# A third long-tile attention head turned by DMA, with the attention products cut into single block pairs

### What does this kernel compute?

```python
q = q * cos + rotate_half(q) * sin
k = k * cos + rotate_half(k) * sin
scores = einsum('bhqd,bhkd->bhqk', q, k) * DH ** -0.5
scores = where(iq >= ik - 128, scores, -inf)
attn = softmax(scores)
out = einsum('bhqk,bhkd->bhqd', attn, v)
x = layernorm(x + out @ Wo.T)
gate, up = split(x @ w_gu.T)            # w_gu, w_down: fp4 with fp16 scales
y = (silu(gate) * up) @ w_down.T
x = layernorm(x + y / sqrt(mean(y * y) + 1e-6))
```

### What does the change do?

Head 2 of the first 32 units is also turned by a DMA transpose, into a new double-buffered tile `Td2`, issued in the slot after the unit's last row has been started. TensorE then transposes head 3 alone, and a group holds four block pairs where it held two pairs of two heads, so there are half as many transposes and about half as many copies from PSUM. The products of a group are no longer one block of instructions in the order: `pieces` yields one entry for each block pair, and each is placed by itself between the score chunks. Products of head 2 stand in the second half of a unit. The row of head 2 is padded to an even number of blocks, as those of heads 0 and 1 were, and its probabilities always lie in `Pbig[1]`. To make room, the output tile `Ost` is four small buffers, one for each unit of a tile, and each is stored by itself.

```diff
--- before.py
+++ after.py
@@ -72,7 +72,7 @@
 CH0 = [0]
 for _r in range(NROW):
     CH0.append(CH0[-1] + U_CH[_r // 4])
-U_GRP = [(U_PAIR[u] + 1) // 2 if u < 32 else U_PAIR[u] for u in range(NU)]
+U_GRP = [(U_PAIR[u] + 3) // 4 if u < 32 else U_PAIR[u] for u in range(NU)]
 GRP0 = [0]
 for _u in range(NU):
     GRP0.append(GRP0[-1] + U_GRP[_u])
@@ -83,7 +83,12 @@
 def group_pairs(g):
     u = GRP_UNIT[g]
     j = g - GRP0[u]
-    return range(2 * j, min(2 * j + 2, U_PAIR[u])) if u < 32 else range(j, j + 1)
+    return range(4 * j, min(4 * j + 4, U_PAIR[u])) if u < 32 else range(j, j + 1)
+
+
+def pieces(g):
+    n = len(group_pairs(g))
+    return [("B", (g, i)) for i in range(n - 1)] + [("A", g)]
 
 
 def on_dve(g):
@@ -101,7 +106,7 @@
 
 
 def by_dma(u, hh):
-    return u < 32 and hh < 2
+    return u < 32 and hh < 3
 
 
 def row_blocks(s):
@@ -137,11 +142,12 @@
             p = [("T", GRP0[u] + x) for x in range(a, b)]
         if _s <= 133:
             end = GRP0[u] + U_GRP[u] * quarter // 4
-            late = [("A", x) for x in range(_av, end)]
+            late = [e for x in range(_av, end) for e in pieces(x)]
             _av = end
     m = sorted([((i + 0.45) / len(q), e) for i, e in enumerate(q)]
-               + [((i + 0.5) / len(p), e) for i, e in enumerate(p)]
-               + [((i + 1.3) / (len(late) + 0.3), e) for i, e in enumerate(late)]
+               + [((i + (0.9 if len(q) > 2 and len(p) < 2 else 0.5)) / len(p), e)
+                  for i, e in enumerate(p)]
+               + [((i + 0.97) / len(late), e) for i, e in enumerate(late)]
                + [((i + 0.6) / W_SLOT.count(_s), ("W", W_SLOT.index(_s) + i))
                   for i in range(W_SLOT.count(_s))]
                + [((i + 0.6) / V_SLOT.count(_s), ("V", V_SLOT.index(_s) + i))
@@ -230,7 +236,8 @@
     Qt = [sb(f"Qt{b}", 160 + 4 * b, [128, NH, 128], BF16) for b in range(2)]
     mask = [sb(f"mask{b}", 168 + 0.5 * b, [128, 2, 128], BF16) for b in range(2)]
     PTs = [sb(f"PTs{b}", 176 + 2 * b, [128, 512], F32) for b in range(4)]
-    Ost = [sb(f"Ost{b}", 184 + 4 * b, [128, NH, 128], BF16) for b in range(2)]
+    Td2 = [sb(f"Td2h{b}", kb, [128, 32, 128], BF16) for b, kb in enumerate((128, 184))]
+    Ost = [sb(f"Ost{b}", 192 + b, [128, 4, 128], BF16) for b in range(4)]
 
     WO_KB = [116 + 4 * x for x in range(11)] + [20, 24, 28] + [52, 56]
     wo = [sb(f"wo{h}", WO_KB[h], [128, D], BF16) for h in range(NH)]
@@ -303,10 +310,10 @@
     dQt = [sem("dQtA"), sem("dQtB")]
     dMk = [sem("dMkA"), sem("dMkB")]
     dIf = sem("dIf")
-    dPT, dPT1, tH1 = sem("dPT"), sem("dPT1"), sem("tH1")
+    dPT, dPT1, dPT2, tH1 = sem("dPT"), sem("dPT1"), sem("dPT2"), sem("tH1")
     gLp = sem("gLp")
     gNeg = sem("gNeg")
-    dOs = [sem("dOsA"), sem("dOsB")]
+    dOs = [sem(f"dOs{g}") for g in range(4)]
     tQK, tT, tAV = sem("tQK"), sem("tT"), sem("tAV")
     vS, vM, vRc, vEv = sem("vS"), sem("vM"), sem("vRc"), sem("vEv")
     aE, aEv = sem("aE"), sem("aEv")
@@ -362,7 +369,7 @@
         if s >= 128:
             return Psml[s % 8]
         u, hh = divmod(s, 4)
-        return (Pd, Pbig[0], Pbig[3 * (u % 2) + 1], Pbig[3 * (u % 2) + 2])[hh]
+        return (Pd, Pbig[0], Pbig[1], Pbig[3 * (u % 2) + 2])[hh]
 
 
     EPI = {140 + 9 * j: j for j in range(8)}
@@ -400,7 +407,7 @@
         def group_box(g):
 
             u, js = GRP_UNIT[g], group_pairs(g)
-            return pair_rows(u, js[0]), (256 if u < 32 else 512) * len(js)
+            return pair_rows(u, js[0]), (128 if u < 32 else 512) * len(js)
 
 
         @blk.tensor
@@ -499,11 +506,11 @@
                         if e == 0:
                             te.wait_ge(dIf, 16)
                             te.wait_ge(aA, NVJ)
-                        h0 = 2 if u < 32 else 0
+                        h0 = 3 if u < 32 else 0
                         for j in group_pairs(e):
                             n = pair_rows(u, j)
                             for hh in range(h0, 4):
-                                c0 = 256 * (j - group_pairs(e)[0]) + 128 * (hh - h0)
+                                c0 = 128 * (j - group_pairs(e)[0]) + 128 * (hh - h0)
                                 ins = te.transpose(
                                     pt(e)[:n, c0:c0 + 128],
                                     P_row(4 * u + hh).ap().bitcast(F32)[:, 128 * j:128 * j + n],
@@ -551,6 +558,7 @@
                         if e % 8 == 7:
                             ins.then_inc(tWo, 1)
                     else:
+                        e, part = e if kind == "B" else (e, len(group_pairs(e)) - 1)
                         u = GRP_UNIT[e]
                         if on_dve(e):
                             te.wait_ge(vEv, DVE_EV[e + 1])
@@ -562,11 +570,12 @@
                             te.wait_ge(dPT, 16 * (u + 1))
                             te.wait_ge(dPT1, 16 * (u + 1))
                         g = u % 4
-                        w = 256 if u < 32 else 512
-                        h0 = 2 if u < 32 else 0
-                        for j in group_pairs(e):
+                        w = 128 if u < 32 else 512
+                        h0 = 3 if u < 32 else 0
+                        js = group_pairs(e)
+                        for j in js[part:part + 1] if u < 32 else js:
                             n = pair_rows(u, j)
-                            c0 = 256 * (j - group_pairs(e)[0])
+                            c0 = 128 * (j - group_pairs(e)[0])
                             both = bf(PTs[e % 4][:n, c0:c0 + w]).rearrange(
                                 "p (q t) -> p q t", t=2)
 
@@ -581,6 +590,19 @@
                                             start=False, stop=False)
                                     if jj == U_PAIR[u] - 1:
                                         ins.then_inc(tH1, 1)
+                            if u < 32:
+                                for jj in range(max(0, 2 * j - U_PAIR[u]),
+                                                max(0, 2 * j + 2 - U_PAIR[u])):
+                                    n1 = pair_rows(u, jj)
+                                    if jj == 0:
+                                        te.wait_ge(dPT2, 16 * (u + 1))
+                                    for t in range(2):
+                                        ins = te.matmul(
+                                            bank(6)[:, 256:384],
+                                            Td2[u % 2][:n1, 2 * jj + t, :],
+                                            Vs[jj // 2][:n1, 2 * (jj % 2) + t,
+                                                        128 * g:128 * g + 128],
+                                            start=False, stop=False)
                             for t in range(2):
                                 val = Vs[j // 2][:n, 2 * (j % 2) + t, 128 * g:128 * g + 128]
                                 last = j == U_PAIR[u] - 1 and t == 1
@@ -594,7 +616,8 @@
                                     ins = te.matmul(bank(6)[:, 0:128],
                                                     Td[u % 2][:n, 2 * j + t, :], val,
                                                     start=False, stop=last)
-                        ins.then_inc(tAV, 1)
+                        if kind == "A":
+                            ins.then_inc(tAV, 1)
 
 
             def x2_transposes(x):
@@ -721,12 +744,14 @@
                 if s == 0:
                     sc.wait_ge(gLp, 1)
                 if mine and u >= 1:
-                    sc.wait_ge(dPT1 if hh else dPT, 16 * u)
+                    sc.wait_ge((dPT, dPT1, dPT2)[hh], 16 * u)
                 if s == 131:
                     sc.wait_ge(dPT1, 16 * 32)
+                if s == 133:
+                    sc.wait_ge(dPT2, 16 * 32)
                 if hh == 0 and u >= 2:
                     sc.wait_ge(vRc, u - 1)
-                if hh == (2 if u < 32 else 0) and u >= 2:
+                if hh == (3 if u < 32 else 0) and u >= 2:
                     sc.wait_ge(tT, GRP0[u - 1])
                 sc.activation(P_row(s)[:, :b], S_row(s)[:, :b], AF.Exp,
                               bias=mneg[:, s % 4:s % 4 + 1], scale=-1.0,
@@ -1177,9 +1202,9 @@
                         gp.dma_start(out=wo[h][:], in_=wo_in[h]).then_inc(dWo[h], 16)
                 gp.wait_ge(aO, u + 1)
                 gp.wait_ge(vRc, u + 1)
-                if g == 0 and k >= 2:
-                    gp.wait_ge(dOs[k % 2], 16 * (k // 2))
-                gp.tensor_tensor(Ost[k % 2][:, 4 * g:4 * g + 4, :],
+                if k >= 1:
+                    gp.wait_ge(dOs[g], 16 * k)
+                gp.tensor_tensor(Ost[g][:],
                                  Oraw[u % 2][:].rearrange("p (h q) -> p h q", h=4),
                                  rr[:, u % 4, :].unsqueeze(2).broadcast_to([128, 4, 128]),
                                  ALU.mult).then_inc(gO, 1)
@@ -1217,7 +1242,8 @@
             load_q(1)
 
             def load_on(k):
-                sy.wait_ge(dOs[k % 2], 16 * (k // 2 + 1))
+                for g in range(4):
```

(29 more changed lines are left out.)

### What did one profiled run look like?

One profiled execution on the slowest core, in us unless ns is written; L12 is line 12 of the kernel. 1 busy time (PEld: TensorE's weight loads), 2 busy tenths in 40 slices (PEclk: granted clock), 3 DMA queues, 4 the chain that ended last, 5 costly groups with the idle time before them and its releaser, 6 DMA issues.

```text
span 3397.8 us, 57244 instructions; the slowest of 8 cores (3395.4 to 3397.8 us)
## 1 busy us (share of the span) xinstructions
PE 3278.9 (97%) x20768; PEld 1819.7 (54%) x20768; DVE 2302.8 (68%) x4580; ACT 1076.3 (32%) x1365; POOL 87.8 (3%) x106
## 2 busy tenths in 40 slices
PE   6999989999988999999999999999999999999997
PEld 2776756766666766644444444444444444444443
DVE  2665679998888776466666665555576667655557
ACT  0000029998988766511111110000011111100113
POOL 0000000000001000100000000000000000000000
PEclk9999999999999999999999999999999999999998
DMA  9724225665666745594333321322232322211214
GB/s 166 133 54 78 55 63 104 122 127 103 113 115 115 127 78 103 111 211 126 95 93 97 94 87 38 90 63 63 66 112 87 97 81 87 75 53 38 63 39 178
DMA packets 421972, 322.59 MB, mean 95 GB/s; under 512 B 344640, under 2 KB 355008, under 8 KB 411840
## 3 DMA queue, kind: packets, MB, share of 16 engines
q1 hardware_dynamic: 413824, 281.17, 33.9%
q0 software_dynamic: 7872, 37.75, 7.1%
HBM read 212.96 MB, written 71.30 MB: 84 GB/s over the span
## 4 chain that ended last, share of the span: by engine, by line
PE 89%; DVE 5%; issue 4%; DMA 1%; ACT 1%; DVEq 0%; POOL 0%; ACTq 0%; another core or an unknown queue 0%; SPq 0%; POOLq 0%
PE ps L667 35%; PE ps L688 16%; PE ps L439 7%; PE ps L474 6%; PE ps L589 4%; PE ps L507 4%; PE ps L428 3%; PE ps L536 3%; PE ps L619 3%; PE ps L434 3%; DVE Sbig L916 3%; PE ps L577 1%; PE ps L594 1%; DMA wk<-wk_in 1%; PE ps L628 1%
## 5 line engine op out<-in xcount | busy, mean ns | idle before, releaser
L667 PE MATMUL ps<-x2T,dec 128*128 128x512 bf16 x5504 | 1188.3, 379 | 0.0
L667 PEld LDWEIGHTS ps<-x2T,dec 128*128 128x128 bf16 x5504 | 538.6, 98 | 649.4
L688 PE MATMUL ps<-dec,hT 128*128 128x512 bf16 x2592 | 560.8, 379 | 0.0
L916 DVE TENSOR_SCALAR_CACHE_REDUCE Sbig<-ps 128x1024 f32<-128x1024 f32 (+3 forms) x456 | 492.0, 1121 | 37.9 <-PE ps L474 19.8
L474 PE MATMUL ps<-K,Qt 128*128 128x512 bf16 (+2 forms) x1264 | 377.0, 366 | 43.6 <-DVE Sbig L916 30.8
L688 PEld LDWEIGHTS ps<-dec,hT 128*128 128x128 bf16 x2592 | 253.2, 98 | 307.3 <-issue 4.7
L979 DVE TENSOR_SCALAR dec<-X 128x512 uint16<-128x512 uint16 x792 | 183.3, 288 | 310.4 <-PE ps L688 198.7
L823 ACT ACTIVATE sil<-ps 128x512 f32<-128x512 f32 x176 | 95.8, 596 | 836.8 <-PE ps L667 831.0
L991 DVE TENSOR_TENSOR dec<-dec,X 128x2048 bf16<-128x2048 f16 x264 | 323.6, 1226 | 27.8 <-DVE dec L989 0.5
L589 PE MATMUL ps<-V,PTs 128*128 128x128 bf16 (+1 forms) x3120 | 288.8, 219 | 10.3 <-ACT Oraw L749 6.5
L731 ACT ACTIVATE Pbig<-Sbig,mneg 128x4096 bf16<-128x4096 f32 (+13 forms) x94 | 289.7, 3082 | 22.8 <-DMA Td1h<-Pbig 12.5
(11 more groups left out here) (115 smaller groups left out, 2910.5 us busy)
## 6 DMA issues: line engine op xcount, KB each, us to landing
X<-units_in SPq DMA_DIRECT2D x264, 256.0 KB, 2.7
xs<-x_in POOLq DMA_DIRECT2D x7, 2048.0 KB, 19.1
wq<-wq_in POOLq DMA_DIRECT2D x4, 2048.0 KB, 83.6
qd<-Qst SPq DMA_DIRECT2D x64, 128.0 KB, 1.8
Qt<-qd SPq DMA_DIRECT2D x16, 512.0 KB, 5.6
ond<-Ost SPq DMA_DIRECT2D x16, 512.0 KB, 3.6
wo<-wo_in POOLq DMA_DIRECT2D x16, 512.0 KB, 31.7
xw<-xres_in SPq DMA_DIRECT2D x32, 256.0 KB, 4.8
```

Of the source, the lines that this page charges most:

```text
L667: ins = te.matmul(bank(4 * (m % 2) + 2 * up + half), wt[:, n, 128 * b:128 * b + 128], x2T[:, 4 * n + b, 512 * half:512 * half + 512], star ...
L688: ins = te.matmul(bank(tt), hT[:, 11 * n + b, 128 * tt:128 * tt + 128], wt[:, n, :], start=(b == 0 and n == 0), stop=(b == 10 and n == 3))
L916: v.tensor_scalar(S_row(s)[:, 1024 * e:1024 * e + wid], sbuf2(n)[:, :wid], -SCALE, None, ALU.mult, ALU.min, accum_out=mm[:, s % 4, e:e + 1 ...
```

### How long did it take before?

| | before |
|---|---|
| median of 3 runs, us | 3407.21 |
| lowest of 3, us | 3405.73 |
| profiled execution, us | 3399.32 |
| its span on the slowest core, us | 3397.8 |
| PE / DVE / ACT / POOL busy, share of the span | 97 / 68 / 32 / 3% |
| granted TensorE clock | 0.996 |
| all DMA queues, share of 16 engines | 33.9 + 7.1 + 0.3 + 0.1% |

### What did the forecast say?

TensorE, VectorE and ScalarE were taken as level in long-tile attention, so only VectorE's idle 49 us could return: less 16 us floor and 4 us padding, 29 us, two thirds counted, about 19 us; 3388 us, range 3370 to 3412.

### Faster or slower?

About level: a run takes 0.2% more time than it did.

| | before | after |
|---|---|---|
| lowest of 15 runs, us | 3404.88 | 3410.34 |
| ratio after / before | | 1.002, 95% interval 1.0011 to 1.003 |
| profiled execution, us | 3399.32 | 3412.58 |
| its span on the slowest core, us | 3397.8 | 3410.9 |

The changed kernel is slower by 0.2%, about 7 us; the forecast was 19 us faster.

What follows compares the result with a forecast made beforehand.

Steps and rivals of the forecast that it cites:

- What the change removes: Long-tile attention: half the fp32 transposes on TensorE, about 59 us, and 104 of 220 ScalarE evictions, about 57 us.
- The step that failed: Long-tile attention: only VectorE's idle time can come back; two thirds of the remaining 29 us, about 19 us, was counted on.
- a floor of 3%: Longest tiles, 600 to 700 us: VectorE busy 97.07 of 100 us, so about 3% idle, 16 us, looks like its floor.
- 4 us for padding: Long tiles: head 2 padded to even block counts in seven of eight tiles, 28 rows, about 4 us more on VectorE.
- The finer placing of the products: Long-tile attention: products keep their number and only stand more finely between the chunks; no size was given.
- The danger that was named: Long-tile units: DMA transposes queue up, exponentials wait, each of 32 units ends up 1 us longer, 3440 us.

### Why was the prediction wrong?

The change took half of the transposes from TensorE and half of the evictions from ScalarE in long-tile attention, turned a third head by DMA, and placed the products singly. The forecast was 3388 us, 19 us faster; it became 0.2% slower (interval 0.11% to 0.3%), about 7 us.

**What the change removes was sized about right.** Forecast were 59 us of transposes on TensorE and 57 us of evictions (copies from PSUM) on ScalarE. Measured from 510 to 1060 us, transposes fell from 117.7 to 60.4 us and evictions from 110.9 to 55.0 us. (104 evictions at 586 ns are 61 us and not 57; nothing hangs on that.)

**The step that failed is the one that turned this into time.** The prediction took VectorE's idle time (49 of 550 us), left off a floor of 3% that it read in the longest tiles and 4 us for padding, and counted on two thirds of the rest, 19 us, as idle time that busy TensorE and ScalarE had caused. None of it came back. From the end of row 0 to the end of row 127 VectorE was idle 55 to 58 us before, over the eight cores, and 57 to 61 us after, and busy 518 us before and 523 to 524 us after. The main cause is that VectorE and its exchange of score chunks with TensorE set the pace. In tiles of 32 blocks VectorE is full (97 of 100 us) and a row takes 5.01 us in both kernels. In shorter tiles its idle time sits at the end of a row (22 of the 25 us that it waits for TensorE's chunks in 550 us): the last chunk is short, and TensorE needs 0.7 us to refill the buffer that has just come free. That time hangs on the length of the last chunk and on what stands in TensorE's order at that place, and not on how much TensorE has to do in all.

At one such place, in the 25-block tile, the changed kernel puts more products ahead of the refill (0.44 us instead of 0.23) and VectorE waits 0.69 us instead of 0.48. Two runs show the same. With only the padding of a row added to the kernel before, the last chunk became 0.14 us longer, the wait behind it 0.13 us shorter (0.65 to 0.52), and rows of that tile took 4.63 us as before. With the change kept, but its products in whole blocks and products and transposes at their old positions, TensorE had as little work as in the changed kernel, and the time rose to 70 us above the kernel before, VectorE's waits ahead of full chunks from 29 to 91 us. The floor read from the longest tiles was no floor for the others. Summed up over 550 us of one core, the waits between rows did shrink by 9.6 us in the changed kernel, and those for TensorE's chunks inside a row grew by 7.4 us.

The Trainium skill has this pattern in "Perfetto Trace Analysis", under Optimization Strategy: the same gap repeated on the engine that should be saturated "can mean there isn't enough SBUF/PSUM for the next tile to be allocated". The trace has such gaps: 0.48 to 0.69 us between one row and the next where the last chunk is short, ended each time by TensorE's refill of one of two PSUM buffers. That a third buffer would close them no run here shows.

**The finer placing of the products had no term in the forecast.** It was only said that they stand more finely between the chunks. The run with whole blocks puts its worth in this kernel, together with the positions, at some 63 us: without it the change would have cost 70 us, 2%.

**That VectorE's time itself counts** was measured too. With a quarter of the columns left out of VectorE's chunk instructions (954 instead of 1220 ns) the kernel before became 22 us faster, and the changed kernel with the same edit 19 us faster than the kernel before. Of 92 us of VectorE work taken away, some 50 us turned into its waiting for TensorE. With VectorE shortened the relief of the other engines does show, in the 32-block tile 4.75 against 4.89 us a row and some 7 us up to the end of the 25-block tile, but the tiles of 23, 21 and 19 blocks lose it again, and nothing is left over the whole. The Trainium skill's "VectorE: DVE Perf Modes", under Why PSUM operands drop a tier, has fp32 from PSUM in the slowest mode (1x). The rows show about 1.04 ns for each column (1220 less 687 ns for 512 columns); no run here has a faster mode beside it.

**The danger that was named did not come.** The prediction's way to a slower time was a queue of DMA transposes. Their share did rise from 65% to 96%, but exponentials waited 5.7 us in all for the transposes, where they had waited 12.5 us before. With the third transpose cut to one block pair the share fell to 0.66, and the kernel still was 7 us slower than the one before. So DMA took no gain back, and of the loss about 1 us at most, in the 21-block tile.

**The padding** was put at 4 us. Alone it cost 1.4 us, which is within the spread. It added 3.5 us to VectorE's busy time up to row 127, and the waits at the ends of rows took up most of it.

**Where the 7 us come from** is settled only in part. VectorE's busy time up to row 127 grew by 5 us, of which the padding accounts for 3.5, and its idle time, which fell from 55 to 58 us down to 52 to 54 us with the padding alone, did not fall in the changed kernel. Between row ends on core 1 the changed kernel loses 1.1 us up to row 16, 2.3 us from there to row 96, and 2.8 us in the last two long tiles, with 21 and 19 blocks. There a unit has three groups of products for its four slots (a slot is the part of TensorE's order that holds one row's chunks), so that one row in four has none between its chunks and the others more. With VectorE shortened, it was just the three tiles with such units (23, 21 and 19 blocks) that lost, which speaks for this, but without that edit the 23-block tile lost nothing on core 1, so it stays a guess.

The granted clock has a part in it. From 1000 to 1060 us it is 0.97 against 1.00 on core 1, that is, stretches at 1.2 instead of 2.4 GHz, after TensorE was busy 85 of 100 us instead of 91. Such drops between 950 and 1100 us came on six cores, which at row 128 are 6.2 to 10.7 us behind the kernel before; cores 2 and 7 had none and are 6.5 and 6.3 us behind. So the drops can explain up to some 4 us on a core, and the main part remains without them. The drops come with the change: between 560 and 1100 us the kernel before shows none on its eight cores, nor do its forms with the padding or with shorter VectorE instructions on the four cores of the die that was not held back, while the changed kernel with the third transpose cut short has them on all four such cores, the changed kernel with shorter VectorE instructions on three, and the one with whole blocks on one. That a less busy TensorE is their cause is not shown: from 1000 to 1060 us TensorE of the kernel before was busy 51 of 60 us without a drop. The Trainium skill's "TensorE: Matmul & The Clock Gate" describes in Part 1 that the clock of an idle array is halved; the trace shows the half-speed stretches, but around them TensorE was far from idle. No run separated clock, uneven groups, placing and padding.

### What carries over to other kernels?

When three engines look level, ask of each gap of the pacing engine which hand-off ends it, tile size by tile size: work taken from the engine at the other end shortens the gap only if it stood between the freed buffer and its refill. A floor of idle time that is read where the chunks come out even does not hold where the last chunk is short. Work that has to stand between chunks is best placed in pieces shorter than what the other buffer covers: here the same products as blocks of four pairs at the old positions, instead of single pairs, cost some 63 us.

### What was not expected of the hardware?

The DMA engines' share of 0.97, and of 1.06 with shorter VectorE instructions, cost nothing that could be measured in the longest tiles: a row took 4.75 us at 1.06 and 4.76 us at 0.69. A transpose of a full row landed after 7.3 to 8.3 us at a share of 0.97 and after 7.4 to 8.1 us at 0.65. A high share in this view is no proof that DMA sets the pace; the waits for the transposed tiles are the better sign, and over the long tiles those of the exponentials were shorter in the changed kernel (5.7 against 12.5 us).
